# Spreading a block's row copies over its columns and moving the embedding look-ups between steps

## The diff under test

`copies` of a block is no longer written by eight transfers in one go, but two per column, each two columns ahead of its use. In the opening all four loads of the first column are issued ahead of the reordering and of the second copy, and the first `x_rot` is issued by SyncE alone with one semaphore per step. `emb` has two buffers. 24 of the 39 look-ups of block 1 are issued right behind those of block 0; from block 2 on a column's ten look-ups stand as 2, 3, 2 in the steps of layer 0 and 1, 0, 1, 0, 1, 0, 0 behind. `wt1d_sb` and `dense_sb` get 128 partitions, with zeros in those that were not there. The diff, a little cut:

```diff
@@ -101,8 +101,7 @@
 
 def x_steps(n):
 
-    first = 4 * STEPS * n - 2 * STEPS
-    return (first + 7, first + 10) if n == 1 else (first - 3, first)
+    return 4 * STEPS * n - 2 * STEPS - 3, 4 * STEPS * n - 2 * STEPS
 
 
 SIDES = sorted([(at, "x", n, i) for n in range(1, BT) for i, at in enumerate(x_steps(n))]
@@ -117,15 +116,25 @@
     return next(place for place, *rest in SIDE_OF.values() if rest == [kind, n, i])
 
 
+
+LOOKUPS_IN_STEP = (2, 3, 2, 0, 1, 0, 1, 0, 1, 0, 0)
+
+EARLY = 24
+
+
 def lookup_steps(n):
-    begin, end = x_steps(n - 1)[1] + 4 if n > 1 else 2, x_steps(n)[0] - 4
-    return [begin + f * (end - begin) // F0 for f in range(F0)]
-
-
+    if n == 1:
+        return [max(f - EARLY, 0) for f in range(F0)]
+    begin, end = x_steps(n - 1)[0] - 4, x_steps(n)[0] - 4
+    return [t for t in range(begin, end) for _ in range(LOOKUPS_IN_STEP[t % STEPS])][:F0]
+
+
+assert all(len(lookup_steps(n)) == F0 for n in range(1, BT))
 LOOKUPS = {}
 for _n in range(1, BT):
     for _f, _t in enumerate(lookup_steps(_n)):
-        LOOKUPS.setdefault(_t, []).append((_n, _f))
+        if _n > 1 or _f >= EARLY:
+            LOOKUPS.setdefault(_t, []).append((_n, _f))
 
 
 def build(nc, ids, tables, dense_t, w0a, w0b, w1, w2, biases, wt1, wt1d, wt2, wt3, bt1, bt2,
@@ -139,7 +148,7 @@
             return ctx.enter_context(nc.semaphore(name))
 
         ids_sb = sb("ids_sb", [128, 2, F0], I32)
-        emb = sb("emb", [128, F0 * D])
+        emb = sb("emb", [128, 2, F0 * D])
         x_t = sb("x_t", [128, X_BLOCKS, 128])
 
         xa = sb("xa", [128, 2, 10, C])
@@ -165,8 +174,8 @@
         logits = {n: sb(f"logits{n}", [128, 128]) for n in ("01", "2")}
 
         wt1_sb = sb("wt1_sb", [128, 2, U1])
-        wt1d_sb = sb("wt1d_sb", [DENSE, U1])
-        dense_sb = sb("dense_sb", [DENSE, 128])
+        wt1d_sb = sb("wt1d_sb", [128, U1])
+        dense_sb = sb("dense_sb", [128, 128])
         wt2_sb = sb("wt2_sb", [128, U1 // 128, U2])
         wt3_sb = sb("wt3_sb", [128, U2 // 128])
         bt1_sb = sb("bt1_sb", [128, U1 // 128])
@@ -194,7 +203,7 @@
         copies = nc.dram_tensor("copies", (BT, DQ, 2 * COPIES, T12 * C), FP32, kind="Internal").ap()
 
         ids_in = [sem(f"ids_in{b}") for b in range(2)]
-        gathered = sem("gathered")
+        gathered = [sem(f"gathered{b}") for b in range(2)]
         ident_in = sem("ident_in")
         w0_in = sem("w0_in")
         weights_in = sem("weights_in")
@@ -205,6 +214,7 @@
         rows_out = sem("rows_out")
         copies_out = [sem(f"copies_out{q}") for q in range(DQ)]
         rep_in = sem("rep_in")
+        first_rot_in = [sem(f"first_rot_in{i}") for i in range(3)]
         rot_in = sem("rot_in")
         xa_in = [[sem(f"xa_in{b}{c}") for c in range(2)] for b in range(2)]
         xs_in = [sem(f"xs_in{c}") for c in range(2)]
@@ -228,15 +238,6 @@
 
         block = ctx.enter_context(nc.Block())
 
-        def first_rot(queue, tiles):
-
-            queue.wait_ge(x_out, 16 * X_WRITES)
-            rows = scratch[0]
-            for t in tiles:
-                windows = bass.AP(tensor=rows.tensor, offset=rows.offset + t * D * 128,
-                                  ap=[[D * 128, F0], [T0 * D * 128, 3], [1, C]])
-                queue.dma_start(x_rot[0:3 * F0, t], windows).then_inc(rot_in, 16)
-
         def x_tiles(g, c):
             return xs[:, 5 * c - 10:5 * c - 5] if c > 1 else xa[:, g % 2, 5 * c:5 * c + 5]
 
@@ -276,6 +277,15 @@
                     rows = rows_dram[g // 4, g % 4, 0:F0]
                 sp.dma_start(x_rep[0:3 * F0], rows.unsqueeze(1).to_broadcast([F0, 3, C])).then_inc(rep_in, 16)
 
+            def load_first_rot(i):
+
+                _, first, nf, _, _ = CHUNKS[i]
+                rows = scratch[0]
+                for t in range(first, first + nf):
+                    windows = bass.AP(tensor=rows.tensor, offset=rows.offset + t * D * 128,
+                                      ap=[[D * 128, F0], [T0 * D * 128, 3], [1, C]])
+                    sp.dma_start(x_rot[0:3 * F0, t], windows).then_inc(first_rot_in[i], 16)
+
             def load_rot(g):
 
                 sp.wait_ge(mult_s, chunks((g - 1) * STEPS + LAST[0]))
@@ -303,7 +313,7 @@
             def load_dense(n):
                 if n > 0:
                     sp.wait_ge(side_read, side_count("top", n - 1, 1))
-                sp.dma_start(dense_sb[:], dense_t[:, n * 128:(n + 1) * 128]).then_inc(dense_in, 16)
+                sp.dma_start(dense_sb[0:DENSE], dense_t[:, n * 128:(n + 1) * 128]).then_inc(dense_in, 16)
 
             load_ids(0)
             load_ids(1)
@@ -312,62 +322,56 @@
             sp.dma_start(stage0[1], w0b).then_inc(w0_in, 16)
             for n, w in ((1, w1), (2, w2)):
                 sp.dma_start(stage[n], w).then_inc(weights_in, 16)
-            for dst, src in [(bias[:], biases), (wt1_sb[:], wt1), (wt1d_sb[:], wt1d), (wt2_sb[:], wt2),
+            for dst, src in [(bias[:], biases), (wt1_sb[:], wt1), (wt2_sb[:], wt2),
                              (wt3_sb[:], wt3), (bt1_sb[:], bt1), (bt2_sb[:], bt2)]:
                 sp.dma_start(dst, src).then_inc(weights_in, 16)
 
             sp.wait_ge(pads, 1)
+            sp.dma_start(wt1d_sb[0:DENSE], wt1d).then_inc(weights_in, 16)
+
             x_to_scratch(0)
             load_ids(2)
             sp.wait_ge(x_out, 16 * X_WRITES)
             load_rep(0)
-            first_rot(sp, range(T0 // 2))
+            for i in range(3):
+                load_first_rot(i)
             copy_rows(0, 0)
+            for c in range(4):
+                load_x(0, c)
             order_rows(0)
-            for c in range(2):
-                load_x(0, c)
-            for q in range(1, DQ):
-                copy_rows(0, q)
+            copy_rows(0, 1)
             for g in range(SLOTS):
-
-                if g == 3:
-                    order_rows(1)
-                    for q in range(DQ):
-                        copy_rows(1, q)
                 if g % 4 == 3:
                     load_dense(g // 4)
                 if g + 1 < SLOTS:
                     load_rep(g + 1)
                     load_rot(g + 1)
-                if g % 4 == 2 and 2 < g and g + 2 < SLOTS:
+                if g % 4 == 2 and g + 2 < SLOTS:
                     n = (g + 2) // 4
                     x_to_scratch(n)
                     if n + 2 < BT:
                         load_ids(n + 2)
-                load_x(g, 2)
-                load_x(g, 3)
+                if g > 0:
+                    load_x(g, 2)
+                    load_x(g, 3)
                 if g + 1 < SLOTS:
                     if g == 0:
                         sp.wait_ge(low_weights, 3)
                     load_x(g + 1, 0)
                     load_x(g + 1, 1)
-                if g % 4 == 2 and g + 2 < SLOTS:
-                    n = (g + 2) // 4
-                    if n == 1:
-                        x_to_scratch(1)
-                        load_ids(3)
-                    else:
+                if g + 2 < SLOTS:
+                    n, q = (g + 2) // 4, (g + 2) % 4
+                    if q == 0:
                         order_rows(n)
-                        for q in range(DQ):
-                            copy_rows(n, q)
+                    copy_rows(n, q)
             sp.wait_ge(y_free, 16 * BT)
 
         @block.gpsimd
         def _(pool):
             def lookup(n, f):
                 nc.gpsimd.indirect_dma_start(
-                    emb[:, f * D:(f + 1) * D], None, tables[f],
-                    bass.IndirectOffsetOnAxis(ids_sb[:, n % 2, f:f + 1], 0)).then_inc(gathered, 16)
+                    emb[:, n % 2, f * D:(f + 1) * D], None, tables[f],
+                    bass.IndirectOffsetOnAxis(ids_sb[:, n % 2, f:f + 1], 0)).then_inc(gathered[n % 2], 16)
 
             def low_part(t):
                 _, _, _, np_, _ = CHUNKS[t % STEPS]
@@ -406,12 +410,15 @@
             pool.wait_ge(ids_in[0], 16)
             for f in range(F0):
                 lookup(0, f)
+            pool.wait_ge(ids_in[1], 16)
+            for f in range(EARLY):
+                lookup(1, f)
             for t in range(END):
                 for n, f in LOOKUPS.get(t, ()):
                     if f == 0:
                         pool.wait_ge(ids_in[n % 2], (n // 2 + 1) * 16)
 
-                        pool.wait_ge(side_ready, side_count("x", n - 1, 1))
+                        pool.wait_ge(side_ready, side_count("x", n - 2, 1))
                 if has_chunk(t) and CHUNKS[t % STEPS][3]:
                     low_part(t)
                 for n, f in LOOKUPS.get(t, ()):
@@ -517,7 +524,6 @@
             act.wait_ge(pads, 1)
             x_side(0, 0, 1)
             x_side(0, 1, 2)
-            first_rot(act, range(T0 // 2, T0))
             copy_x0(0)
             for t in range(END):
                 now = layer_at(t, HIDDEN_AT)
@@ -551,9 +557,11 @@
                 layer, first, nf, np_, nd = CHUNKS[t % STEPS]
                 g, k = column(t), chunks(t) - 1
                 if layer == 0:
```

(14 more changed lines are left out.)

## The program it belongs to

```python
e = stack([tbl_f[ids[:, f]] for f in range(39)], axis=1)      # (2048, 39, 16)
x0 = xk = e
for W, b in [(w0, b0), (w1, b1), (w2, b2)]:                    # W: (39, fields of xk, 128)
    z = relu(einsum('bhd,bkd,hks->bsd', x0, xk, W) + b[None, :, None])
    xk, part = z[:, :64], z[:, 64:]                            # the last layer keeps all of z
    direct.append(part)
z = sum(concatenate(direct, axis=1), axis=-1)                  # (2048, 256)
h = relu(concatenate([z, dense_ctx], axis=1) @ W_top1 + b_top1)
h = relu(h @ W_top2 + b_top2)
y = h @ W_top3
```

## Where the time went without the edit

| | before |
|---|---|
| time, median of 3 runs | 2884.89 us |
| profiled execution, its own time | 2873.82 us |
| its span | 2872.0 us |
| TensorE busy | 2460.0 us (86%), mean granted clock 0.95 |
| VectorE busy | 2329.7 us (81%) |
| GpSimd busy | 2051.8 us (71%) |
| ScalarE busy | 1432.3 us (50%) |
| DMA moved | 527.94 MB, mean 184 GB/s |
| DMA engines, share of the span | SyncE's queue 71.8%, GpSimd's look-ups 2.7% |
| look-ups (624) | 594.8 us busy, 953 ns each |

### Profiler output for the unedited kernel

One profiled execution on the slowest core, in us unless ns is written; L12 is line 12 of the kernel. 1 busy time (PEld: TensorE's weight loads), 2 busy tenths in 40 slices (PEclk: granted clock), 3 DMA queues, 4 the chain that ended last, 5 costly groups with the idle time before them and its releaser, 6 DMA issues.

```text
span 2872.0 us, 26506 instructions
## 1 busy us (share of the span) xinstructions
PE 2460.0 (86%) x8848; PEld 1625.8 (57%) x8848; DVE 2329.7 (81%) x1747; ACT 1432.3 (50%) x1689; POOL 2051.8 (71%) x1812
## 2 busy tenths in 40 slices
PE   0496898979889797996989899798997979899898
PEld 0254565646556565664656556465664656566565
DVE  1396797978889787996888799787987988799896
ACT  0153454645445454553545455454554545455454
POOL 6286777777777777876777787777877777785555
PEclk9798999999999999998999999999999999999998
DMA  3777677778858778787778868778787877878771
GB/s 99 201 179 185 152 193 192 184 194 195 211 151 204 192 183 207 179 209 169 176 202 195 214 160 205 193 180 207 183 207 180 193 196 184 211 177 213 186 173 37
DMA packets 120822, 527.94 MB, mean 184 GB/s; under 512 B 21390, under 2 KB 47134, under 8 KB 80289
## 3 DMA queue, kind: packets, MB, share of 16 engines
q1 hardware_dynamic: 100164, 520.12, 71.8%
q0 software_dynamic: 19968, 5.15, 2.7%
q10 hardware_dynamic: 552, 0.97, 0.1%
HBM read 518.29 MB, written 57.68 MB: 201 GB/s over the span
## 4 chain that ended last, share of the span: by engine, by line
PE 43%; POOL 20%; DMA 15%; DVE 12%; issue 8%; ACT 1%; SPq 1%; POOLq 0%; DVEq 0%; ACTq 0%
PE z L665 15%; DMA xs<-copies 15%; POOL low L381 11%; PE z L681 10%; PE z L674 8%; PE z L675 8%; DVE prod L570 7%; POOL emb L368 6%; DVE low L586 3%; DVE pp L578 2%; POOL total L391 1%; ACT high L502 1%; PE side L642 1%; PE side L640 1%; PE side L646 1%
## 5 line engine op out<-in xcount | busy, mean ns | idle before, releaser
L381 POOL TENSOR_TENSOR low<-prod,high 128x512 fp32r<-128x512 f32 x1024 | 1296.7, 1290 | 626.2 <-ACT high L502 552.1
L502 ACT ACTIVATE high<-prod 128x1024 fp32r<-128x1024 f32 x512 | 542.0, 1059 | 583.5 <-DVE prod L570 564.5
L506 ACT ACTIVATE high<-pp 128x1024 fp32r<-128x1024 f32 x512 | 525.7, 1027 | 502.1 <-DVE pp L578 499.3
L368 POOL DMA_INDIRECT emb<-in_tbl,ids_sb x624 | 594.8, 953 | 167.0 <-issue 130.7
L570 DVE TENSOR_TENSOR prod<-xs,y 128x1536 f32<-128x1536 f32 x256 | 447.6, 1748 | 242.9 <-DMA xs<-copies 236.5
L586 DVE TENSOR_TENSOR low<-pp,high 128x1024 fp32r<-128x1024 f32 x512 | 623.2, 1217 | 2.2 <-ACT high L506 2.2
L570 DVE TENSOR_TENSOR prod<-xa,y 128x1536 f32<-128x1536 f32 x256 | 447.8, 1749 | 115.9 <-PE z L665 88.1
L674 PE MATMUL z<-high,w1h 128*128 128x512 f32 x1024 | 521.3, 509 | 0.0
L674 PE MATMUL z<-high,w2h 128*128 128x512 f32 x1024 | 510.7, 499 | 0.0
L681 PE MATMUL z<-low,w1h 128*128 128x512 f32 x1024 | 299.0, 409 | 225.4 <-DVE low L586 201.0
L665 PE MATMUL z<-prod,w0f 128*128 128x512 f32 x896 | 401.1, 596 | 24.0 <-DVE prod L570 24.0
(11 more groups left out here) (44 smaller groups left out, 1907.8 us busy)
## 6 DMA issues: line engine op xcount, KB each, us to landing
xa<-copies SPq DMA_DIRECT2D x128, 1280.0 KB, 21.9
xs<-copies SPq DMA_DIRECT2D x128, 1280.0 KB, 11.1
x_rot<-rows_dram SPq DMA_DIRECT2D x63, 1638.0 KB
copies<-scratch SPq DMA_DIRECT2D x128, 320.0 KB
x_rep<-rows_dram SPq DMA_DIRECT2D x63, 234.0 KB
emb<-in_tbl,ids_sb POOLq DMA_INDIRECT x624
rows_dram<-scratch SPq DMA_DIRECT2D x16, 480.0 KB
scratch<-x_t SPq DMA_DIRECT2D x16, 256.0 KB, 7.9
```

What stands on the lines that cost most here:

```text
L368: nc.gpsimd.indirect_dma_start(emb[:, f * D:(f + 1) * D], None, tables[f], bass.IndirectOffsetOnAxis(ids_sb[:, n % 2, f:f + 1], 0)).then_i ...
L381: ins = nc.gpsimd.tensor_tensor(low[:, k % RING_L, i], prod[:, k % RING_S, nf + i], high[:, k % RING_H, i].bitcast(FP32), ALU.subtract)
L502: nc.scalar.activation(high[:, k % RING_H, 0:np_], prod[:, k % RING_S, nf:nf + np_], ACT.Copy).then_inc(high_p, 1)
L506: nc.scalar.activation(high[:, k % RING_H, np_:np_ + nd], pp[:, 0:nd], ACT.Copy).then_inc(high_d, 1)
```

## A guess before measuring

The prediction saw a loop of 64 columns whose late steps mostly end on a transfer. Savings of about 200 us (burst), 50 (subtraction) and 5 (first product) made 2885 - 255 = 2630 us, 8 in 10 between 2565 and 2715.

## Timing with the edit

Change in run time: -10.9%.

| | before | after |
|---|---|---|
| time, median of 4 runs | 2883.22 us (2880.4 to 2885.55) | 2571.39 us (2563.81 to 2574.21) |
| ratio, 95% interval | 1 | 0.8915 (0.8893 to 0.8936) |
| span of the profiled execution | 2872.0 us | 2570.9 us |
| TensorE busy, mean granted clock | 2460.0 us (86%), 0.95 | 2394.7 us (93%), 0.985 |
| VectorE busy | 2329.7 us (81%) | 2325.2 us (90%) |

The work is the same; 301.1 us of span are gone, and VectorE's idle time (span less busy) fell from 542.3 to 245.7 us, by 296.6 us. The view of waits of the kernel after shows where (engine, line, releaser; us in total, times, longest). The first two rows answer to the earlier trace rows, the others are what VectorE still waits for.

A forecast was written before the change was run, and what follows sets the result against it.

The forecast's parts named there:

- That the copies' burst holds up `xs`, and that two copies per column do not: In the column loop and opening: issuing two copies per column leaves 35 of VectorE's 236.5 us waits, saving about 200 us.
- That the wait for GpSimd's subtraction falls by 50 of 117.0 us because the look-ups stand in layer 0: In layer 0, where GpSimd idles 9.72 us, seven look-ups just fit; perhaps 50 of TensorE's 117.0 us go.
- The 5 us for an earlier first product: In the opening: the first product begins earlier, counted as a saving of 5 us.
- That the transfers leave little room, so that columns stay at 38.9 us: In the column loop: transfers' busy share is 33.4 us per column, so columns take 38.9 us, not down to 37.5.
- The fear that seven look-ups in a row fill their queue: At GpSimd's look-ups: a full queue costing 9.72 us every second column would make 2630 into about 2940 us; slower 0.04.

## Review

### Why the prediction was right, and which terms were too small

The forecast was 2630 us, between 2565 and 2715; measured were 2571.4 us, near the lower bound: the terms added up to 255 us of saving where 312 came. The cause of the measured 312 us (2883.2 to 2571.4) is above all the burst of copies. Eight transfers of 320 KB went out in one go once per block, ahead of the next column's `x_rot` and `xs`, and VectorE, without `xs`, stood some 12 us once per block. With this burst alone put back the kernel took 2771.6 us, 200.2 of the 312. Two smaller parts were measured by themselves: the look-ups squeezed into 33 of a block's 44 steps, 39.1 us when put back alone (2610.4 us) and 28.1 us beside the burst (2799.7 us); the order of the opening's loads, 15.2 us (2586.5 us).

- **That the copies' burst holds up `xs`, and that two copies per column do not: right.** The prediction put 200 us on it and left 35 of the 236.5 us of VectorE's waits. In the run after 8.3 us are left, so 228.2 us went; this term was 28 us too small. A part of it is the opening: 25.09 and 22.32 us of these waits were in the first and the fourth column, before the loop had settled. In the kernel before, SyncE issued the `xs` behind a burst on time, 38.0 us after the one before it (38.15 us in the kernel after). It was the `x_rot` ahead of it, issued behind the copies, that went out late: 3.5 us before `xs`, where 12.3 to 12.6 us lie between them in the columns without a burst. By these rows `xs` came late by what the DMA engines still had to move when it was issued, and not by its own issue:

```profile
1241.54 4.61 SPq L297 DMA_DIRECT2D xs<-copies  x2
...
1276.05 0.81 SPq L284 DMA_DIRECT2D x_rot<-rows_dram  x1
1279.53 4.61 SPq L297 DMA_DIRECT2D xs<-copies  x2
```

- **That the wait for GpSimd's subtraction falls by 50 of 117.0 us because the look-ups stand in layer 0: the size was right by luck, the reason was wrong.** The wait fell by 47.4 us, to 69.6. But with the look-ups spread evenly, about one in each step, the wait was 46.5 us and the kernel took 2565.8 us, no more than with two or three of them in the layer-0 steps. What helps is that they have 44 steps in place of 33, which the second buffer `emb` allows; in 33 steps the wait was 97.2 us and the time 2610.4 us. An estimate of GpSimd's work in a column, from its rows, agrees: eight pairs of subtractions of 2.54 us, two additions of 1.29 us and, in the 33 steps, 39 / 33 x 11 = 13 look-ups of 1.25 us with their gaps are 20.3 + 2.6 + 16.3 = 39.2 us, more than the 37.5 us of a column without look-ups; in 44 steps, with 9.75 look-ups, it is 35.1 us.
- **What VectorE lost behind TensorE was not a term of its own.** VectorE's wait for TensorE's last contractions fell from 97.5 to 27.9 us, by 69.6 us, where the sum had 50 us for all that comes from GpSimd. With the look-ups put back into 33 steps alone it was 60.0 us, which shows about half of this fall to be theirs; with the burst alone put back it did not rise (16.3 us). With the 228.2 us of `xs` this makes 297.8 of the 296.6 us of idle time that went; the rest nearly cancels (the wait for the first `x_rot` is 5.3 us shorter, and a new wait of 9.8 us for the second column's `x_rot` stands against it). The 5 us for an earlier first product stayed unsettled: it began 7.8 us earlier in the kernel after (77.64 to 69.80 us), but only 1.7 and 2.1 us earlier in two of the runs that have the same first loads.
- **TensorE's clock was left out of the prediction.** Its busy time fell by 65.3 us for the same 8,848 matmuls, and the mean granted clock rose from 0.95 to 0.985. Of the two levels, 1.2 and 2.4 GHz, a stretch behind a wait showed much of the lower one (a mean of 0.64 of full speed lies between them): in the windows of the kernel before (the us of the stretch, the engines' busy times, the clock, the DMA share, GB/s) the clock was 0.64 behind the wait for `xs`, in which TensorE was busy 5.70 of 14 us.

```profile
1248.00:1270.00 22.00, 22.00 (x83) 14.62 (x82) 20.29 (x16) 11.10 (x15) 19.93 (x19) 1.00 0.99 230
1290.00:1304.00 14.00, 5.70 (x23) 3.78 (x21) 1.58 (x2) 1.41 (x2) 5.69 (x6) 0.82 1.01 227
1304.00:1316.00 12.00, 8.47 (x23) 5.80 (x24) 10.46 (x8) 5.34 (x6) 7.64 (x7) 0.64 0.66 175
```

  Without such waits it is 0.99 over the whole loop of the kernel after, and TensorE is busy 1841.94 of 1900 us, 97%, the largest share now, ahead of VectorE's 94%:

```profile
300.00:2200.00 1900.00, 1841.94 (x6877) 1242.75 (x6876) 1794.60 (x1342) 1105.52 (x1307) 1585.48 (x1400) 0.99 0.86 214
```

  The Trainium skill, "TensorE: Matmul & The Clock Gate", section "What's actually happening", says that "the default state is throttled, and activity releases the throttle"; the fall to 0.64 behind the idle stretch agrees. How much of the gain is the clock's was not measured by itself. With the burst alone put back the clock was 0.959 and TensorE was busy 2415.6 us, 20.9 more than in the kernel after; but VectorE's waits for `xs` rose by 202.4 us (8.3 to 210.7) and the span by 199.3 us, so the waits alone make up what that run lost, and nothing of it is left for the clock.
- **That the transfers leave little room, so that columns stay at 38.9 us: too careful.** From the mean of 44.9 us that was given, 255 us over 64 columns would lead to 40.9 us; the 38.9 fits the 42.84 us that lie between the columns of the kernel before from the second on. In the kernel after the columns came to 38.24 us, with a DMA share of 0.86 in the loop where the kernel before had 0.77. What held up `xs` was that eight copies stood together ahead of it, not the sum of the bytes, which is the same (527.9 MB). The Trainium skill, "DMA: Bandwidth & Descriptors", section "Two DMAs through the same engine are not ordered", states that within one queue of a DMA engine descriptors start in order; the `xs` that came 25 us after its issue behind the burst, against a median of 11 us, fits that.
- **The fear that seven look-ups in a row fill their queue: it did not happen.** The longest gap ahead of a look-up in the kernel after is 0.3 us, where the kernel before had stops of 5.46, 7.35, 9.72 and 3.22 us. That a full queue was behind those stops was assumed; no run shows what was.

**Not settled.** With the burst and the 33 steps put back (2799.7 us), 81.7 us are still missing to the time before (2881.4 us beside it); the order of the opening's loads may be 15.2 us of it, what it cost when put back alone. By the two timelines (76.1 us of span) 9.0 us lie ahead of the second column, 26.4 us in the next seven columns, 34.0 us in the 52 columns behind them and 6.7 us at the end. Of the 34.0 us some 17 are two columns of 47.6 us (40.2 and 37.7 in that run) in which GpSimd stood 7.35 and 9.72 us ahead of a look-up. Why it stood there was not found, and what the padding and the early look-ups of block 1 are worth was not tried alone.

### What to carry to other kernels

When a queue feeds several users, look at what stands ahead of the urgent transfer: here the same bytes, moved in small portions between the urgent loads, were worth 200 of 312 us. Before placing filler work in the gaps of an engine, count how many of it fall on a step at all: a second buffer that gives it more steps paid off here, while choosing the steps paid nothing. A clock that is lower where an engine has waited need not be a cost of its own: with the burst put back, the waits for the late tiles made up the whole difference.

### What was not expected of the hardware

Eight copies took SyncE 23.19 us to issue at a DMA share of 0.99 in the loop of the kernel before, but 7.06 us when issued at 224 us, where the share was 0.59 (224 to 232 us). The share alone does not make an issue long: in the kernel after two copies take 1.41 us at a share of 1.01 (1332.4 to 1334.0 us), and the first two of the burst took as long; it was the fourth of the eight that took 10.52 us by itself. While SyncE stood there, the loads behind were not issued.

GpSimd's four long stops ahead of a look-up in the kernel before (at 336.46, 838.07, 1343.12 and 1838.62 us) stand exactly 113 look-ups apart: ahead of the 114th, 227th, 340th and 453rd of the 624. Ahead of the 566th, another 113 further, the gap is only 0.14 us. They came in none of the runs with the second `emb`; the trace names no releaser for them. With the look-ups in 33 steps, gaps of 1.4 us ahead of a look-up came every 78 look-ups, at the same place of every second block: every 312 us with two copies per column (595.71, 907.38, 1219.09 us and on), and in the run with the burst as well.
